# ScalarE applies exponential or gelu to one column of constants at each change between the two functions

## The diff under test

A tile `table` of 128x2 float32 is set to zero at the start. At the first tile of a pass that needs the other function than the pass before it, ScalarE first applies the new function to one column of `table` and writes the other, and only then waits for the tile's inputs. A semaphore of its own, `table_set`, orders these writes among themselves.

```diff
+        table = sb("table", [P, 2], F32)
...
                 dve.memset(neg_half[:, :], -0.5)
+                dve.memset(table[:, :], 0.0)
...
+                    def load_table(T, function):
+
+                        k = T // TILES
+                        turns = sum(PASSES[q][1] != PASSES[q - 1][1] for q in range(1, k))
+                        if turns:
+                            act.wait_ge(table_set, turns)
+                        act.activation(table[:, 0:1], table[:, 1:2], function).then_inc(table_set, 1)
+
                     def tile(T, g, kind, a, n):
                         s = T % RING
+                        if n == 0 and T and PASSES[T // TILES - 1][1] != kind:
+                            load_table(T, ACT.Exp if kind == "att" else ACT.Gelu)
                         if T >= RING:
                             if PASSES[(T - RING) // TILES][1] == "ffn":
                                 act.wait_ge(pl_made, pl_count(T - RING))
```

More of the change, by code:

```diff
@@ L879, in build @@
                  "wh_ps wh_made mean_ps mean_hi mean_lo sp_made rows_ps rows_made t_ps t_made s8_ps s8_made "
-                 "spr_made colmax_made rr_ps rr_made v_ps x_made p_made pl_made tile_done acc_free rinv_made acc_read elu_exp var_made rstd_made nmr_made ln_plain "
+                 "spr_made colmax_made rr_ps rr_made v_ps x_made p_made pl_made tile_done acc_free rinv_made acc_read elu_exp var_made rstd_made nmr_made ln_plain table_set "
                  "ln_made r3_made l3_copy w_in w_hi w_lo w_out dve_step stored_0 stored_1 const_loaded").split()
@@ L884, in build @@
          wh_ps, wh_made, mean_ps, mean_hi, mean_lo, sp_made, rows_ps, rows_made, t_ps, t_made, s8_ps, s8_made,
-         spr_made, colmax_made, rr_ps, rr_made, v_ps, x_made, p_made, pl_made, tile_done, acc_free, rinv_made, acc_read, elu_exp, var_made, rstd_made, nmr_made, ln_plain,
+         spr_made, colmax_made, rr_ps, rr_made, v_ps, x_made, p_made, pl_made, tile_done, acc_free, rinv_made, acc_read, elu_exp, var_made, rstd_made, nmr_made, ln_plain, table_set,
          ln_made, r3_made, l3_copy, w_in, w_hi, w_lo, w_out, dve_step, stored_0, stored_1, const_loaded) = sems
```

## What the kernel has to compute

```python
for l in range(3):
    scores = si[:, :, None] + sj[:, None, :] + attn_b[l]
    scores = jnp.where(scores >= 0, scores, 0.2 * scores)
    attn = softmax(jnp.where(mask, scores, -inf), axis=-1)      # exponential
    h = layernorm(x + einsum('bij,bjd->bid', attn, x), g1[l], beta1[l])
    ff = gelu(h @ W1[l] + b1[l]) @ W2[l] + b2[l]                # gelu
    x = layernorm(h + ff, g2[l], beta2[l])
```

## Where the time went without the edit

| | before |
|---|---|
| median of 3 runs | 3459.56 us (3459.05 to 3459.82) |
| profiled execution | 3459.41 us, span 3457.5 us |
| TensorE matmuls (PE) busy | 3224.4 us, 93% of the span |
| VectorE (DVE) busy | 2714.8 us, 79% |
| ScalarE (ACT) busy | 1735.3 us, 50% |
| granted TensorE clock, mean | 0.974 of full speed |

### Its profile

One profiled execution on the slowest core, in us unless ns is written; L12 is line 12 of the kernel. 1 busy time (PEld: TensorE's weight loads), 2 busy tenths in 40 slices (PEclk: granted clock), 3 DMA queues, 4 the chain that ended last, 5 costly groups with the idle time before them and its releaser, 6 DMA issues. The chain is left out here.

```text
span 3457.5 us, 50881 instructions
## 1 busy us (share of the span) xinstructions
PE 3224.4 (93%) x17780; PEld 2302.2 (67%) x17780; DVE 2714.8 (79%) x8079; ACT 1735.3 (50%) x3111; POOL 189.0 (5%) x166
## 2 busy tenths in 40 slices
PE   6899898999999999999998999999998899999997
PEld 4566676667666677766775667766676677776665
DVE  4788788887668888887757888888776888888776
ACT  3544444445554444445564444444556444444554
POOL 0000000000000000000000000000000000000000
PEclk8999999999999999999999999999999999999999
DMA  6100101020100000102010000002100000000000
GB/s 179 49 1 1 50 1 49 1 85 26 37 13 1 1 25 1 37 26 85 13 37 1 1 25 1 37 1 72 40 25 25 1 1 25 1 25 1 1 1 25
DMA packets 43901, 88.88 MB, mean 26 GB/s; under 512 B 5984, under 2 KB 27904, under 8 KB 43648
## 3 DMA queue, kind: packets, MB, share of 16 engines
q1 hardware_dynamic: 43648, 85.65, 7.4%
HBM read 70.96 MB, written 14.68 MB: 25 GB/s over the span
## 5 line engine op out<-in xcount | busy, mean ns | idle before, releaser
L1295 PE MATMUL acc<-feat,p 128*128 128x258 f32 x4096 | 969.7, 388 | 31.0 <-ACT p L1477 29.7
L1295 PEld LDWEIGHTS acc<-feat,p 128*128 128x128 f32 x4096 | 776.6, 192 | 190.7 <-ACT p L1477 49.8
L1477 ACT ACTIVATE p<-xt,st 128x512 f32<-128x512 f32 x640 | 445.9, 720 | 564.7 <-DVE xt L1812 558.2
L1812 DVE SCALAR_TENSOR_TENSOR xt<-s_row,n8t,vu 128x512 f32<-128x512 f32 x768 | 551.3, 745 | 225.8 <-PE vu L1274 191.5
L1334 PE MATMUL vu<-yT,w1h 128*128 128x512 f16 x1536 | 462.0, 383 | 35.4 <-ACT ph L1493 19.8
L1490 ACT ACTIVATE p<-vu,b1c 128x512 f32<-128x512 f32 x384 | 264.0, 687 | 402.2 <-PE vu L1334 396.1
L1618 DVE CUSTOM_DVE_ANT_0 junk<-t_row,mask 128x512 bf16<-128x512 f32 x640 | 404.6, 686 | 1.0
L1505 POOL TENSOR_TENSOR rstd<-vare,neg_half 128x4 f32<-128x4 f32 x160 | 188.3, 1177 | 3261.4 <-DVE vare L1676 3261.4
L1349 PE MATMUL acc<-w2h,ph 128*128 128x256 f16 x1536 | 364.2, 273 | 0.0
L1349 PE MATMUL acc<-w2l,ph 128*128 128x256 f16 x1536 | 364.0, 273 | 0.0
L1272 PE MATMUL vu<-maskT,ident_big 128*128 128x512 fp8e4 x768 | 296.3, 386 | 38.0 <-DVE xt L1812 34.4
(11 more groups left out here) (156 smaller groups left out, 3984.9 us busy)
## 6 DMA issues: line engine op xcount, KB each, us to landing
adj_sb<-in_adj_dram SPq DMA_DIRECT2D x64, 512.0 KB, 4.2
x_in<-in_x_dram SPq DMA_DIRECT2D x8, 1024.0 KB, 5.6
out_dram<-x_cur SPq DMA_DIRECT2D x16, 512.0 KB, 3.0
adj_sb<-in_L_gnn_W_dram SPq DMA_DIRECT2D x6, 1024.0 KB, 6.8
w1h<-w_split SPq DMA_DIRECT2D x9, 512.0 KB, 3.2
w1l<-w_split SPq DMA_DIRECT2D x9, 512.0 KB, 4.3
w2h<-w_split SPq DMA_DIRECT2D x9, 512.0 KB, 6.0
w2l<-w_split SPq DMA_DIRECT2D x9, 512.0 KB, 7.1
```

The costliest lines, as they stand in the source:

```text
L1295: last = pe.matmul(acc[:, c, 0:R], p32[:, s, c * P:(c + 1) * P], moving(g, a)[:, j, :], start=(j == 0), stop=(j == NC - 1 and a not in (0, ...
L1477: act.activation(p32[:, s, :], xt[:, A % RING, :], ACT.Exp, bias=t_j).then_inc(p_made, 1)
L1812: dve.scalar_tensor_tensor(out=xt[:, A % RING, :], in0=s8_row[g][:, half * HALF:(half + 1) * HALF], scalar=n8t[g][:, j:j + 1], in1=vu[:, T ...
```

## Timing with the edit

Run time stayed within half a per cent, down by 0.37%.

The changed kernel took 3446.31 us (median of 6 runs, 3443.69 to 3449.73), the kernel before 3459.69 us (median of 6, 3456.13 to 3460.77). The ratio is 0.9963 with a 95% interval of 0.9950 to 0.9976, so the gain is about 13 us (8 to 17). The profiled execution of the changed kernel was the slowest of its six: 3449.73 us, with a span of 3447.8 us against 3457.5 us before, at a mean granted clock of 0.972 against 0.974.

The account below looks back on a forecast made before the run. TensorE, busy for 93% of the span, was taken as the bound. Gains at changes to gelu summed to 18.3 us, those to exponential to nothing, giving 3441.5 us, 0.5% faster, range 3437 to 3450 us.

Parts of the forecast that it names:

- The load on the path: At changes to gelu, the 1.28 us table load delays first gelus; TensorE waits 19.8 us in 20 waits for their bank.
- The 20 single gains: Ahead of third hidden tiles after changes to gelu: 4 x 1.28 + 12 x 0.87 + 4 x 0.69 = 18.3 us.
- The changes to exponential: At first exponentials, idle time of 1.74 us on average holds the load, but no TensorE wait follows: gain nothing.
- VectorE should move along and give little back: In feed-forward passes VectorE waits for gelus, so it should follow earlier gelus and cost little; no size given.
- The predicted other side: First real tile still loads after its wait, early load only adds work: about 3461 us; chances 0.04 within 0.2%, 0.02 slower.

## Afterwards

### Why the prediction was right in its direction and too high in its sum

**The load on the path: right.** The prediction took the 1.28 us table load ahead of each first gelu for the delay that TensorE waits for ahead of the third hidden tile of a feed-forward pass, whose bank the first gelus read: 19.8 us in 20 waits. That is the main cause of the measured gain: with the small activation ahead of ScalarE's wait these 20 waits are gone from the profile and the kernel takes 3446.3 us instead of 3459.7 us; with the same activation behind the wait, 21.1 us of them are back and the kernel takes 3465.4 us. The load itself did not get shorter (1283 ns in every kernel); it runs while ScalarE would idle. The sum of the prediction was 18.3 us of gain (its 3441.5 us is 18.1 us below the time before), and the medians give 13.4 us.

**The 20 single gains: too low by 1.3 us.** The prediction took 1.28 us in 4 passes, 0.87 us in 12 and 0.69 us in the 4 where ScalarE has little idle time, 18.3 us. In the traces, the gap ahead of the third hidden tile shrank by 1.28 us in 3 passes, 1.55 us in one, 0.93 us in 12 and 0.75 us in 4, which is 19.6 us. The 0.75 us stand where ScalarE finishes another copy only 0.9 us ahead of the tile's arrival, so that the load is only partly hidden. The small activation, taken at 0.17 us, lasts 0.20 us, but the next one overlaps it and starts 0.11 us after it.

**The changes to exponential: right within the noise.** The prediction gave them nothing. With the early activation at these alone the kernel took 3457.9 us, a ratio of 0.9998 (0.9989 to 1.0006); with it at the changes to gelu alone, 3443.7 us.

**"VectorE should move along and give little back": wrong.** This is the step that failed: the prediction's sum has no term for what comes back, and 5.8 us came back. VectorE had idle time in the feed-forward passes on the whole, but not at their start. There it works through a chain of its own that starts when the attention pass ends: it scales and adds what stands in `acc`, takes statistics, does maxima of the other graph and some differences `pl`, and normalizes `x_cur`. In one of the two kinds of passes concerned that is 11.5 us before and after the change alike, in the other 9.0 us before and 8.8 us after. TensorE needs that `x_cur` for its transposes. In the kernel before it was ready 0.22 and 0.10 us ahead of them, so no wait showed that this chain was nearly the bound. In the changed kernel TensorE arrives earlier and waits 0.53 to 0.60 us in 8 passes. From the third hidden tile to the transposes it takes 0.75 and 0.69 us longer than before, so 4 x (0.75 + 0.69) = 5.8 us come back. 19.6 - 5.8 = 13.8 us, against 13.4 us measured between the medians. That they agree so closely is partly luck, as single executions of the changed kernel lie 6 us apart. The forecast was 5 us off because the 5.8 us were left out and the gains before them were 1.3 us too small; the two errors partly cancel.

That this is where the gain went was shown by two runs. With these transposes one hidden tile later the changed kernel took 3439.8 us, 6.5 us less, and the 8 waits were gone; that is 19.8 us below the kernel before, the whole of the 19.6 us. The same reordering in the kernel before was worth nothing that can be measured (3459.0 us, ratio 0.9999, 0.9990 to 1.0008).

**The predicted other side: did not happen.** It was a second load at the first real tile, behind its wait, with about 3461 us. The profile shows 48 loads on the small activation and none on the real ones.

**What the profiled execution adds.** Its span fell by only 9.7 us, as it was the slowest of the six and had more time at the lower clock. At 1485 us, the same 32 matmuls took 7.23 us in the kernel before and 8.92 us in the changed one, with the same wait ahead of them; they are the rows of the timeline, first of the kernel before and then of the changed one:

```profile
1485.77 7.23 PE L1295 MATMUL acc<-feat,p 128*128 128x258 f32 x32 [0.39 <-ACT p L1477]
```

```profile
1485.15 8.92 PE L1297 MATMUL acc<-feat,p 128*128 128x258 f32 x32 [0.40 <-ACT p L1489]
```

The busy times by window (us; busy time of PE, PEld, DVE, ACT and POOL with instructions; granted clock; DMA) of the changed kernel show the clock there:

```profile
1440.00:1480.00 40.00, 38.78 (x262) 27.62 (x262) 32.37 (x103) 20.55 (x34) 3.78 (x3) 1.00 0.01 1
1480.00:1500.00 20.00, 18.17 (x74) 12.21 (x74) 17.39 (x46) 6.38 (x10) 1.38 (x1) 0.91 0.00 0
```

In the kernel before, the window from 1480 to 1500 us has a clock of 1.00. A mean clock that is lower by 0.002 over 3450 us is up to 6.9 us of work at full clock. That is enough for the 3 to 4 us by which the single profile falls short of the medians' difference. The trace gives no cause for where such a stretch falls.

### What to carry to other kernels

In these traces a table load of ScalarE starts only when the wait ahead of its activation is over (81.1 us of idle time ahead of 24 loads, ended by the arrival of the input). Where a consumer sits right behind it, a tiny activation of the next function ahead of that wait takes the load off the path, for 0.20 us of ScalarE's time; at the changes to exponential, where TensorE did not wait behind it, this was worth nothing that could be measured. The idle time ahead of the load tells how much can be hidden, and the consumer's wait tells how much can be won.

Before the waits of the busiest engine are added up as a gain, look at the next thing that it takes from each other engine: when it was ready, and by how much. A margin of 0.1 or 0.2 us shows as no wait at all, and little more than it is kept of the gain at such a place until the order of the work is changed as well. Here, in eight passes, one hidden tile moved ahead of the transposes brought 6 us, and only together with the change.

### What the runs showed of the hardware

A change of function costs ScalarE 1.30 us when it was idle: in the kernel before, the first gelu starts 1.30 us after the load's start (1261.00 to 1262.30 us). In the changed kernel the small activation starts 1.29 us after it (1514.85 to 1516.14 us), and behind a running activation the load starts as soon as that one is done (the copy ends at 1514.24 + 0.59 = 1514.83 us). The Trainium skill, "ScalarE: Activation LUTs", section "What ACT_TABLE_LOAD costs", states about 1283 ns for the load, which this trace has to the nanosecond, and about 1380 ns of drain beside it, about 2.66 us for a switch. The drain does not show here: a switch of 2.66 us would not fit between 1514.83 us and the gelu's start at 1516.25 us. The measurement decides: what had to be hidden was 1.3 us.

Copy and identity activations between the exponentials or the gelus triggered no load: 49 loads stand in each kernel, 48 for the changes and one at the start (line 1407 in the changed kernel).

Runs of one kernel differ with the mean granted clock of TensorE. The kernel with the early activation at the changes to gelu alone took 3440.5 to 3441.4 us in three runs with a mean clock of 0.976, 3446.0 and 3447.6 us in two with 0.973, and 3455.4 us in one with 0.971. The lower of the two levels, 1.2 GHz, takes part of the time even in a kernel that keeps TensorE busy for 93% of the span. Differences of 2 or 3 us between kernels are lost in this; they could be read only from the traces, by comparing the same stretch at the same clock.
